# A decoder layer on one core: zeros around the narrow matmuls of maxima, router weights and logits

## The chip, the core and the metric

The kernel runs on one core of a Trainium2 chip. Times are device microseconds (us) from start to end of one execution. TensorE has a matmul queue (PE) and a weight load that overlaps it (PEld); DVE is VectorE, ACT is ScalarE, POOL is GpSimd, SP issues DMAs.

## The reference

Four sequences of 256 tokens with 256 features go through one decoder layer. All weights are float32.

```python
def layernorm(x):                      # eps 1e-5, no affine part
    return (x - mean(x)) / sqrt(var(x) + 1e-5)

# 1. causal self attention: 16 heads of 16, 4 key/value heads, rotary positions
qkv = layernorm(x) @ w_attn            # 256 -> 384
s = rope(q) @ rope(k).T / sqrt(16)     # masked above the diagonal
x = x + rms(softmax(s) @ v @ w_proj)

# 2. cross attention on a context of 256 rows, 16 heads; q and k are RMS-normed
q = rms(layernorm(x) @ q_w + q_b); k = rms(ctx @ k_w + k_b); v = ctx @ v_w + v_b
x = x + softmax(q @ k.T / sqrt(16)) @ v @ o_w + o_b

# 3. feed forward: 8 experts of width 176, 2 per token, and a shared one of 352
p = softmax(layernorm(x) @ gate.T); keep the two largest of 8 per token
x = x + sum_e p[e] * down_e(silu(gate_e(h)) * up_e(h)) + shared(h)
```

The matmuls of the projections are done as three products of a high and a low float32r part; queries, keys and row maxima are split into three bf16 parts.

## The kernel before, in words

Everything of one batch stays in SBUF. Each engine has a list of steps in `PLAN` (lines 41 to 145), written out by hand: `x_m7.2` is the maximum of head 7 of the cross attention of batch 2. An engine works its list strictly in order and waits on semaphores for what another engine owes it. The batches overlap: while batch 0 is in its feed-forward part, batch 1 is in cross attention and batch 3 in self attention. Seven PSUM banks go round in the order `BANKS`; the eighth, `Y`, collects the down projection. At the end only the feed-forward part of batch 3 is left: steps `F` (gate and up product of a chunk of 128 hidden rows), `A` and `D` (down product).

Four kinds of matmul in this list are narrow; the others are full or nearly so (96, 99 or 104 rows or columns count as nearly so here).

- `self_nm` and `x_nm` (`maxima`, L1133 to 1144): the maxima of eight heads, in three bf16 parts, are transposed by a product with the identity. The weights are `mp`, 128 rows and 24 columns (3 x 8); two matmuls for a half of the heads, so four for each attention of each batch. DVE copies the result to `mT` (L896) and SP puts it into three rows of `QT` (L528), from where `self_s` and `x_s` subtract it in the score matmul.
- `gl` (`logits`, L1228): the router's logits come as rows 96 to 103 of the last gate chunk. DVE copies these eight rows to `lgT` (L949, step `lg`), and a product of 8 rows with the identity turns them to 128 tokens x 8.
- `cpt` (`router_out`, L1236): the combine weights `cp`, 128 tokens x 24, are transposed to 24 rows. DVE copies them to `cpT` (L1001).
- `cb` (`weights_of_tokens`, L1244): `cpT` (24 rows) is multiplied with `sel_exp`, 24 x 128 for each of the eleven chunks of the experts, which spreads a token's weight over the hidden rows of its expert. Eleven matmuls for a batch in six steps.

The probabilities times values (`values`, L1169) are narrow too, 17 columns in four places side by side, given by a tile position; they are not touched. The tanh of the gate (`gate_tanh`, L654, ACT) reads the same bank as `lg` does. Step order, bank order and DMA order around all this are given by the lists.

Of the kernel before, what the change touches and what calls it, by code (L numbers as in the profile page):

```python
# [30 lines left out]
SK = SW + 3  # L31
PSLOTS = 5
VW = 32
VC = HD + 1
# [233 lines left out]
def build(nc, a):  # L268
# [6 lines left out]
    with ExitStack() as ctx:  # L275
# [6 lines left out]
        def sig(name, per):  # L282
# [20 lines left out]
        mask_q = sb("mask_q", [P, P], BF16)  # L303
        mask_k = sb("mask_k", [P, P], BF16)
        sel_exp = sb("sel_exp", [3 * E, NEC, P], BF16)
        iota_e = sb("iota_e", [P, E])
# [31 lines left out]
        mx, mr = sb("mx", [P, 3, NH]), sb("mr", [P, TT, NH // 2])  # L338
        mp = sb("mp", [P, 2, TT, 3, NH // 2], BF16)
        mT = sb("mT", [3 * NH // 2, 2, S], BF16)  # L340
# [4 lines left out]
        lgT = stage[:, 0, 2 * S:3 * S]  # L345
        cpT = stage[0:3 * E, 0, 2 * S:2 * S + P].bitcast(BF16)
        flat = stage[:].rearrange("p a n -> p (a n)")
        cb = flat[:, 3 * S:7 * S].rearrange("p (n s) -> p n s", n=2)
        act_p = [sb("act_" + s, [P, 2, S], F32R) for s in "hl"]
        gt = sb("gt", [P, 6, TT, E])  # L350
        gm = sb("gm", [P, 3, TT])
        top, topi, topf = sb("top", [P, TT, 8]), sb("topi", [P, TT, 8], U32), sb("topf", [P, TT, 8])
        cp = sb("cp", [P, TT, 3, E], BF16)

# [6 lines left out]
            sem(n) for n in ("ident_loaded", "rope_loaded", "masks_loaded", "rows_loaded", "sel_loaded"))  # L361
        cross_const, pool_const = sem("cross_const"), sem("pool_const")
        wh_ready, wl_ready = sem("wh_ready"), sem("wl_ready")
# [118 lines left out]
        def move(st, copy, e):  # L482
# [5 lines left out]
            return step  # L488

        def rest(which, e, engine):  # L490
# [68 lines left out]
        def _(e):  # L559
# [10 lines left out]
            def load_masks(b):  # L570
                for dst, name in ((identb, "identb"), (mask_q, "mask_q"), (mask_k, "mask_k")):
                    e.dma_start(dst[:], a[name]).then_inc(masks_loaded, 16)
# [5 lines left out]
            def load_router(b):  # L578
                for dst, name in ((sel_exp, "sel_exp"), (iota_e, "iota_e")):
                    e.dma_start(dst[:], a[name]).then_inc(sel_loaded, 16)  # L580

# [93 lines left out]
            def router_exp(b):  # L675
# [13 lines left out]
                                   lambda b: banks.ready("self_proj", b, 0)),  # L689
                "self_s": exponential("self", S + P), "x_s": exponential("x", 2 * S), "self_y": y_high("self"), "x_y": y_high("x"),  # L690
                "F": gate_tanh, "cb": weights_of_tokens, "A": act_high, "gexp": router_exp})

        @block.gpsimd
        def _(e):
# [54 lines left out]
            def parted(kind):  # L749
# [31 lines left out]
        def _(e):  # L781
# [116 lines left out]

            def values_out(kind):
                def step(b, g):  # L900
                    e.wait_ge(*banks.ready(kind + "_v", b, g))
                    V.tensor_copy(oT[:, g], banks[kind + "_v", b, g][:, 0:S]).then_inc(oT_ready[kind].sem, 1)  # L902
                return step

            def by_head(kind, b, t):
# [41 lines left out]
            def logits(b):  # L947
                e.wait_ge(*banks.ready("F", b, 0))
                V.tensor_copy(lgT[FLAST:FLAST + E, :], banks["F", b, 0][FLAST:FLAST + E, 0:S]).then_inc(lgT_ready.sem, 1)  # L949

            def router(b, k):
# [35 lines left out]
                elif k == 10:  # L987
                    ins = V.tensor_tensor(gt[:, 5], gt[:, 3], gt[:, 2], ALU.mult)
                elif k == 11:
                    ins = V.tensor_copy(cp[:, :, 0], gt[:, 5])  # L990
                elif k == 12:
                    ins = V.tensor_tensor(gt[:, 4], gt[:, 5], cp[:, :, 0], ALU.subtract)
                elif k == 13:
                    ins = V.tensor_copy(cp[:, :, 1], gt[:, 4])
                else:
                    ins = V.tensor_tensor(cp[:, :, 2], gt[:, 4], cp[:, :, 1], ALU.subtract)
                ins.then_inc(gate_step.sem if k < NR - 1 else cp_ready.sem, 1)

            def router_out(b):
                e.wait_ge(*banks.ready("cpt", b, 0))  # L1000
                V.tensor_copy(cpT, banks["cpt", b, 0][0:3 * E, 0:P].bitcast(BF16)).then_inc(cpT_ready.sem, 1)  # L1001

# [18 lines left out]
            def cross_constants(b):  # L1021
                V.memset(V_x[:, :, :, HD:VC], 1.0).then_inc(cross_const, 1)
                e.wait_ge(rows_loaded, 16)
                V.tensor_tensor(rows[:, K_NORM], rows[:, K_NORM], rows[:, Q_NORM], ALU.mult).then_inc(cross_const, 1)

            V.memset(stack_all[:].bitcast(F32), minus_one_twice).then_inc(stack_const, 1)
            program("vector", {
# [6 lines left out]
                "self_nm": maxima_out("self"), "x_nm": maxima_out("x"),  # L1034
                "self_v": values_out("self"), "x_v": values_out("x"), "self_d": denominators("self"), "x_d": denominators("x"),
                "self_o": out_tokens("self"), "x_o": out_tokens("x"), "self_y": y_low("self"), "x_y": y_low("x"),
# [4 lines left out]
        def _(e):  # L1041
# [49 lines left out]
            def unstack(st, which):  # L1091
                _, stk, _, _ = CUT[which]

                def step(b, g):
                    if g == 0:
                        e.wait_ge(*low_ready[which](b, TT))
                    banks.wait_free(e, st, b, g)
                    for h in range(4):
# [4 lines left out]

            def unstack_keys(b):
                if b == 0:
                    e.wait_ge(masks_loaded, 48)
                unstack("self_Tk", "k")(b, 0)

# [37 lines left out]
            def scores(kind):  # L1146
                st = kind + "_s"

                def step(b, h):
# [105 lines left out]
            def down(b, m):  # L1255
# [10 lines left out]
                ins.then_inc(down_done.sem, 1)  # L1266

            program("tensor", {
                "ln0_T": transposed("ln0_T", lambda b: xn_ready[0](b, 1)), "ln1_T": transposed("ln1_T", lambda b: xn_ready[1](b, 1)),
                "ln2_T": transposed("ln2_T", lambda b: xn_ready[2](b, 1)), "qkv": qkv,  # L1270
                "ctx_k": context("ctx_k", W_K, slice(0, D)), "ctx_v": context("ctx_v", W_V, slice(D, 2 * D)),
                "self_Tk": unstack_keys, "self_T": unstack("self_T", "q"), "ctx_T": unstack("ctx_T", "ck"), "x_T": unstack("x_T", "xq"),
                "self_m": self_max, "x_m": x_max, "self_nm": maxima("self"), "x_nm": maxima("x"),
# [63 lines left out]
```

## Time and profile before

| | |
|---|---|
| time, median of 3 runs | 355.44 us (354.49 to 355.71) |
| the profiled execution | 353.3 us, its span 351.5 us |
| PE busy | 313.4 us, 89% of the span, 2868 matmuls |
| DVE, ACT, POOL busy | 242.0, 194.4, 188.6 us |
| mean granted TensorE clock | 0.983 |

The span runs from the first to the last instruction; 1.8 us of the profiled execution lie around it. A matmul's duration in the trace covers its way through the array, and the next one starts long before it ends: two matmuls with a duration of 0.28 us can start 0.12 us apart. So the cost of a matmul in a stream is read from the distance between starts, not from its duration, and a PE shown as 100% busy can hold bubbles.

### The profile page before, as it was taken

How to read it: one execution, taken by the hardware profiler on the slowest of the kernel's cores; microseconds unless marked ns; L12 is line 12 of the kernel's file. 1: busy time of each engine (PE TensorE's matmuls, PEld its weight loads, DVE VectorE, ACT ScalarE, POOL GpSimd, SP SyncE). 2: the span in 40 equal slices, each digit the busy share in tenths (PEclk: the TensorE clock that was granted, in tenths of full speed). 3: DMA queues.
4: the chain of work that ended last, by engine and by line, in shares of the span. 5: the costliest groups of instructions: out<-in, count | busy, mean ns of one | idle time of the engine just before them, and what ended most of it. 6: DMA issues, size and time to landing. Idle time of an engine off the chain costs nothing.

```text
span 351.5 us, 7938 instructions
## 1 busy us (share of the span) xinstructions
PE 313.4 (89%) x2868; PEld 260.9 (74%) x2868; DVE 242.0 (69%) x644; ACT 194.4 (55%) x434; POOL 188.6 (54%) x325
## 2 busy tenths in 40 slices
PE   1489869739888999999999999999999999999994
PEld 0477558526646878666888899779989779998994
DVE  5359569858966969985694899847797725566232
ACT  3362984668575477366727635594641663443351
POOL 4576988957844732513545525545643225553573
PEclk9999999987998999999999999999999999999999
DMA  7223286435232502002050200006200100000000
GB/s 259 100 80 95 68 191 134 136 126 138 74 31 65 134 2 60 3 4 63 2 121 1 62 3 2 33 0 121 63 2 3 34 0 2 2 0 33 1 2 30
DMA packets 40731, 20.03 MB, mean 57 GB/s; under 512 B 33148, under 2 KB 39004, under 8 KB 40692
## 3 DMA queue, kind: packets, MB, share of 16 engines
q1 hardware_dynamic: 39072, 17.35, 19.9%
q10 hardware_dynamic: 1620, 2.17, 2.0%
q8 instruction: 23, 0.38, 0.5%
q14 instruction: 16, 0.13, 0.1%
HBM read 10.40 MB, written 1.05 MB: 33 GB/s over the span
## 4 chain that ended last, share of the span: by engine, by line
PE 72%; DVE 15%; ACT 5%; POOL 4%; issue 3%; DMA 1%; ACTq 0%; POOLq 0%; DVEq 0%
PE bank L1045 31%; PE bank L1264 11%; PE bank L1187 7%; DVE mx L885 4%; PE bank L1129 3%; PE bank L1100 3%; DVE mx L883 3%; ACT prob L640 3%; PE bank L1068 2%; PE bank L1251 2%; PE bank L1164 2%; PE bank L1158 2%; PE bank L1165 1%; PE bank L1199 1%; PE bank L1117 1%
## 5 line engine op out<-in xcount | busy, mean ns | idle before, releaser
L640 ACT ACTIVATE prob<-bank 128x384 f32<-128x384 f32 (+1 forms) x128 | 61.7, 549 | 31.0 <-PE bank L1165 12.1
L747 POOL TENSOR_TENSOR stage<-stage 128x256 f32<-128x256 f32 x44 | 32.3, 737 | 45.5 <-DVE stage L1015 32.0
L741 POOL TENSOR_TENSOR act_l<-stage,act_h 128x256 fp32r<-128x256 f32 (+1 forms) x56 | 41.3, 746 | 27.7 <-ACT act_h L673 27.6
L1010 DVE SCALAR_TENSOR_TENSOR stage<-stage,bank 128x256 f32<-128x256 f32 (+1 forms) x56 | 23.0, 414 | 31.6 <-ACT stage L659 31.0
L673 ACT CAST act_h<-stage 128x256 fp32r<-128x256 f32 (+1 forms) x56 | 22.7, 408 | 38.1 <-PE bank L1264 22.4
L885 DVE TENSOR_REDUCE mx<-bank 128x2 f32<-128x512 f32 x64 | 39.8, 681 | 2.5 <-PE bank L1129 2.5
L659 ACT ACTIVATE stage<-bank 128x256 f32<-128x256 f32 (+1 forms) x56 | 21.6, 386 | 26.5 <-PE bank L1045 16.8
L1264 PE MATMUL bank<-wd_h,act_h 128*128 128x256 f32 (+1 forms) x112 | 34.1, 304 | 1.6 <-POOL act_l L741 1.6
L1045 PE MATMUL bank<-fT_h,wg_h 128*128 128x256 f32 (+1 forms) x112 | 34.4, 307 | 0.6 <-DVE fT_l L816 0.6
L883 DVE TENSOR_REDUCE mx<-bank 128x3 f32<-128x384 f32 x64 | 32.0, 549 | 2.2 <-PE bank L1119 2.0
L1264 PE MATMUL bank<-wd_l,act_h 128*128 128x256 f32 (+1 forms) x112 | 31.6, 282 | 0.0
L1264 PE MATMUL bank<-wd_h,act_l 128*128 128x256 f32 (+1 forms) x112 | 31.5, 281 | 0.0
L1045 PE MATMUL bank<-fT_l,wg_h 128*128 128x256 f32 (+1 forms) x112 | 31.4, 280 | 0.0
L1045 PE MATMUL bank<-fT_h,wg_l 128*128 128x256 f32 (+1 forms) x112 | 31.4, 280 | 0.0
L1045 PE MATMUL bank<-fT_h,wu_l 128*128 128x256 f32 (+1 forms) x112 | 31.3, 279 | 0.0
L1045 PE MATMUL bank<-fT_h,wu_h 128*128 128x256 f32 (+1 forms) x112 | 31.3, 279 | 0.0
L1045 PE MATMUL bank<-fT_l,wu_h 128*128 128x256 f32 (+1 forms) x112 | 31.2, 278 | 0.0
L902 DVE COPY oT<-bank 128x256 f32<-128x256 f32 x32 | 13.5, 421 | 16.4 <-PE bank L1187 15.8
L1045 PEld LDWEIGHTS bank<-fT_h,wg_h 128*128 128x128 f32 (+1 forms) x112 | 20.9, 187 | 4.6 <-issue 4.0
L1264 PEld LDWEIGHTS bank<-wd_h,act_h 128*128 128x128 f32 (+1 forms) x112 | 21.2, 190 | 3.9 <-ACT act_h L673 2.0
L1015 DVE SCALAR_TENSOR_TENSOR stage<-stage,bank 128x256 f32<-128x256 f32 (+1 forms) x56 | 22.6, 414 | 0.9
L1100 PE MATMUL bank<-identb,stack 128*96 128x128 bf16 x144 | 12.6, 246 | 10.5 <-POOL stack L503 5.8
(182 smaller groups left out, 980.8 us busy)
## 6 DMA issues: line engine op xcount, KB each, us to landing
stage<-in_wg SPq DMA_DIRECT2D x4, 442.0 KB, 3.2
stage<-in_wu SPq DMA_DIRECT2D x4, 440.0 KB, 3.5
stage<-in_wd SPq DMA_DIRECT2D x4, 384.0 KB, 3.2
x_res<-in_x SPq DMA_DIRECT2D x4, 256.0 KB, 7.0
rot<-in_ctxT ACTq DMA_DIRECT2D x4, 256.0 KB, 2.9
out<-x_res SPq DMA_DIRECT2D x4, 256.0 KB, 2.1
rows<-in_rows ACTq DMA_DIRECT2D x1, 896.0 KB, 7.7
stage<-in_w_attn SPq DMA_DIRECT2D x1, 384.0 KB, 3.7
```

The lines of the kernel that those rows point to most:

```text
L640: A.activation(prob[:, prob_turn[kind + "_s", b, h], 0:width], banks[kind + "_s", b, h][:, 0:width], ACT.Exp, scale=HD ** -0.5)\
L673: A.copy(act_p[0][0:r, m % 2], act[0:r, m % 2]).then_inc(ah_ready.sem, 1)
L741: L.tensor_tensor(act_p[1][0:r, m % 2], act[0:r, m % 2], act_p[0][0:r, m % 2], ALU.subtract).then_inc(al_ready.sem, 1)
L747: L.tensor_tensor(act[:, n % 2], act[:, n % 2], cb[:, c // 2 % 2, c % 2 * S:(c % 2 + 1) * S], ALU.mult).then_inc(fc_ready.sem, 1)
L883: ins = V.tensor_reduce(mx[:, :, h], ps[:, 0:3 * P].rearrange("p (b k) -> p b k", k=P), AX.X, ALU.max)
L885: ins = V.tensor_reduce(mx[:, 0:TT, h], two(ps[:]), AX.X, ALU.max)
L1010: V.scalar_tensor_tensor(part, part, 1.0, g, ALU.add, ALU.mult).then_inc(fa_ready.sem, 1)
L1015: V.scalar_tensor_tensor(part, part, 0.5, u, ALU.mult, ALU.mult).then_inc(fb_ready.sem, 1)
L1045: ins = e.matmul(out, lhs[i][:, c, lcols], rhs[j][:, c, rcols], start=n == 0, stop=n == len(todo) - 1, skip_group_check=True)
L1100: ins = e.transpose(heads_of(st, b, g)[:, h, tile(t)], stk[:, t, 4 * g + h, :], identb[:])
L1187: ins = e.matmul(o, v, p, start=kt == 0, stop=kt == TT - 1, skip_group_check=True, tile_position=(0, VW * j))
L1264: ins = e.matmul(two(Y[:])[:, t], act_p[ai][0:r, m % 2, tile(t)], wd[wi][0:r, c, :], start=m == 0 and t == 0 and i == 0, stop=m == NCH - 1 ...
```

## The change

`mp` and `cp` get 72 columns instead of 24, `sel_exp` and `cpT` 72 rows instead of 24; what is added is zero, written once by POOL at the start. The logits' product takes rows 0 to 103 instead of 96 to 103, with rows 0 to 103 of eight columns of the identity, so that the gate values above the logits meet zeros. The number of columns that stream through the array is the same in each of these matmuls, and so are the step lists and bank order.

Around it: `lgT` is copied whole (104 rows), and since this writes rows that the tanh's buffer borders on, tanh of the first chunk now waits for this copy instead of for the bank. `gt` moves into the staging buffer. The mask of the self scores is made with `mask_q` as weights and the identity streaming, instead of the identity as weights and `mask_k` streaming, so `mask_k` and its load go. `values_out` is moved to where ACT could use it, and a step `warm` and a memset of `prob` for it are added, but no list has a `warm` step or an ACT `self_v`.

```diff
+WIDE = 72
-        sel_exp = sb("sel_exp", [3 * E, NEC, P], BF16)
+        sel_exp = sb("sel_exp", [WIDE, NEC, P], BF16)
-        mp = sb("mp", [P, 2, TT, 3, NH // 2], BF16)
+        mp_wide = sb("mp", [P, 2, TT, WIDE], BF16)
+        mp = mp_wide[:, :, :, 0:3 * NH // 2].rearrange("p a t (r h) -> p a t r h", r=3)
-        cpT = stage[0:3 * E, 0, 2 * S:2 * S + P].bitcast(BF16)
+        cpT = stage[0:WIDE, 0, 2 * S:2 * S + P].bitcast(BF16)
-        gt = sb("gt", [P, 6, TT, E])
+        gt = stage[:, 0, 2 * S + P:2 * S + P + 6 * TT * E].rearrange("p (k t e) -> p k t e", t=TT, e=E)
+        cp_wide = sb("cp", [P, TT, WIDE], BF16)
...
-                for dst, name in ((identb, "identb"), (mask_q, "mask_q"), (mask_k, "mask_k")):
+                for dst, name in ((identb, "identb"), (mask_q, "mask_q")):
...
+                e.wait_ge(wide_zero, 3)
+                for dst, name in ((sel_exp[0:3 * E], "sel_exp"), (iota_e[:], "iota_e")):
...
-                e.wait_ge(*banks.ready("F", b, n))
+                if n == 0:
+                    e.wait_ge(*lgT_ready(b, 1))
+                else:
+                    e.wait_ge(*banks.ready("F", b, n))
...
+            for wide in (sel_exp, mp_wide, cp_wide):
+                L.memset(wide[:].bitcast(F32), 0.0).then_inc(wide_zero, 1)
...
-                V.tensor_copy(lgT[FLAST:FLAST + E, :], banks["F", b, 0][FLAST:FLAST + E, 0:S]).then_inc(lgT_ready.sem, 1)
+                V.tensor_copy(lgT[0:FLAST + E, :], banks["F", b, 0][0:FLAST + E, 0:S]).then_inc(lgT_ready.sem, 1)
...
+            V.memset(prob[:, 0], 0.0).then_inc(warm_ready, 1)
...
-                    ps = banks[st, b, half][0:3 * NH // 2, 0:S]
+                    ps = banks[st, b, half][0:WIDE, 0:S]
-                        ins = e.matmul(ps[:, tile(t)], mp[:, half, t].rearrange("p r h -> p (r h)"), identb[:], start=True, stop=True,
+                        ins = e.matmul(ps[:, tile(t)], mp_wide[:, half, t], identb[:], start=True, stop=True,
...
-                        e.matmul(diagonal(ps), identb[:], mask_k[:].unsqueeze(1).to_broadcast([P, 2, P]),
+                        e.matmul(diagonal(ps), mask_q[:], identb[:].unsqueeze(1).to_broadcast([P, 2, P]),
...
-                    ins = e.matmul(banks["gl", b, 0][:, t * E:(t + 1) * E], lgT[FLAST:FLAST + E, tile(t)],
-                                   ident[FLAST:FLAST + E, FLAST:FLAST + E], start=True, stop=True, skip_group_check=True)
+                    ins = e.matmul(banks["gl", b, 0][:, t * E:(t + 1) * E], lgT[0:FLAST + E, tile(t)],
+                                   ident[0:FLAST + E, FLAST:FLAST + E], start=True, stop=True, skip_group_check=True)
...
-                    ins = e.transpose(banks["cpt", b, 0][0:3 * E, 0:P].bitcast(BF16)[:, tile(t)],
-                                      cp[:, t].rearrange("p r e -> p (r e)"), identb[:])
+                    ins = e.transpose(banks["cpt", b, 0][0:WIDE, 0:P].bitcast(BF16)[:, tile(t)], cp_wide[:, t], identb[:])
...
+WARM = ()
```

## Rows read from the trace of the kernel before

**Rows 1.** The page: busy time of the engines, and the chain's shares by engine.

```profile
PE 313.4 (89%) x2868; PEld 260.9 (74%) x2868; DVE 242.0 (69%) x644; ACT 194.4 (55%) x434; POOL 188.6 (54%) x325
...
PE 72%; DVE 15%; ACT 5%; POOL 4%; issue 3%; DMA 1%; ACTq 0%; POOLq 0%; DVEq 0%
```

**Rows 2.** Busy by stretch: PE, PEld, DVE, ACT, POOL; then clock, DMA share, GB/s.

```profile
170.00:210.00 40.00, 40.00 (x387) 35.53 (x386) 30.34 (x74) 21.14 (x50) 20.01 (x35) 1.00 0.18 41
...
290.00:345.00 55.00, 54.54 (x446) 51.66 (x444) 27.87 (x85) 22.80 (x57) 30.40 (x44) 1.00 0.02 6
112.00:170.00 58.00, 55.62 (x551) 43.59 (x550) 48.30 (x137) 35.59 (x83) 22.80 (x48) 1.00 0.19 43
0.00:112.00 112.00, 81.80 (x765) 61.45 (x766) 78.24 (x187) 68.89 (x139) 77.31 (x137) 0.95 0.43 116
```

**Rows 3.** Waits of PE from 112 to 352 us: total, times, longest.

```profile
PE bank L1264 <- POOL act_l L741: 1.6, 1, 1.6
```

**Rows 4.** PE in order of time: start us, us; a `cb` step between full matmuls.

```profile
245.00 0.28 PE L1264 MATMUL bank<-wd_h,act_l 128*128 128x256 f32 x1
245.22 0.39 PE L1251 MATMUL bank<-stage,sel_exp 24*128 24x256 bf16 x2
...
245.75 0.28 PE L1045 MATMUL bank<-fT_l,wg_h 128*128 128x256 f32 x1
```

**Rows 5.** PE in order of time: a 96-row bf16 run between full matmuls.

```profile
202.80 0.28 PE L1264 MATMUL bank<-wd_h,act_l 128*128 128x256 f32 x1
202.93 0.83 PE L1129 MATMUL bank<-KT_x,QT 96*128 96x256 bf16 x6
...
203.71 0.29 PE L1264 MATMUL bank<-wd_l,act_h 128*128 128x256 f32 x1
```

**Rows 6.** PE in order of time: an `x_nm` step between full matmuls.

```profile
267.93 0.28 PE L1045 MATMUL bank<-fT_h,wu_l 128*128 128x256 f32 x1
268.13 0.28 PE L1141 MATMUL bank<-identb,mp 128*24 128x128 bf16 x2
...
268.56 0.28 PE L1045 MATMUL bank<-fT_l,wg_h 128*128 128x256 f32 x1
```

**Rows 7.** PE in order of time: transposes of 96 columns between full matmuls.

```profile
253.08 0.28 PE L1045 MATMUL bank<-fT_h,wu_l 128*128 128x256 f32 x1
253.19 0.61 PE L1100 MATMUL bank<-identb,stack 128*96 128x128 bf16 x8
...
253.81 0.28 PE L1264 MATMUL bank<-wd_l,act_h 128*128 128x256 f32 x1
```

**Rows 8.** L1251, L1141, L1240, L1232 alone, 170 to 352 us: PE, PEld; clock, DMA.

```profile
170.00:352.00 182.00, 7.19 (x38) 2.44 (x38) 0.99 0.11 25
170.00:352.00 182.00, 1.41 (x10) 0.52 (x10) 0.99 0.11 25
170.00:352.00 182.00, 0.85 (x6) 0.31 (x6) 0.99 0.11 25
170.00:352.00 182.00, 1.82 (x12) 1.55 (x12) 0.99 0.11 25
```

**Rows 9.** Two lines' instructions: ns min/median/max, first and last start.

```profile
L1251 PEld LDWEIGHTS bank<-stage,sel_exp x44: 90/92/94, 161.9 to 334.5; 24*128 24x128 bf16 x44
L1100 PEld LDWEIGHTS bank<-identb,stack x144: 119/123/204, 19.0 to 254.7; 128*96 128x96 bf16 x144
L1100 PE MATMUL bank<-identb,stack x144: 217/219/342, 19.0 to 254.8; 128*96 128x128 bf16 x144
```

**Rows 10.** DVE in order of time: `lg.3`, and the router after it.

```profile
312.62 0.43 DVE L949 COPY stage<-bank 8x256 f32<-8x256 f32 x1
...
314.40 0.17 DVE L961 TENSOR_REDUCE gm<-bank 128x2 f32<-128x16 f32 x1 [0.45 <-PE bank L1232]
```

**Rows 11.** Span and mean granted clock of the core; then a stretch, as in rows 2.

```profile
core 0: 351.5 us, clock 0.983
...
77.00:84.00 7.00, 4.95 (x32) 3.92 (x32) 5.18 (x10) 6.89 (x17) 3.72 (x6) 0.51 0.52 134
```

More of the change, by code:

```diff
@@ L149 @@
          "1435460123640412365026502645016425031264560310234561034251034621053642051364205136452016")
+WARM = ()
+WARM_FIRST = 3
 def tokens(engine):
@@ L303, in build @@
         mask_q = sb("mask_q", [P, P], BF16)
-        mask_k = sb("mask_k", [P, P], BF16)
-        sel_exp = sb("sel_exp", [3 * E, NEC, P], BF16)
+        sel_exp = sb("sel_exp", [WIDE, NEC, P], BF16)
         iota_e = sb("iota_e", [P, E])
@@ L349, in build @@
         act_p = [sb("act_" + s, [P, 2, S], F32R) for s in "hl"]
-        gt = sb("gt", [P, 6, TT, E])
+        gt = stage[:, 0, 2 * S + P:2 * S + P + 6 * TT * E].rearrange("p (k t e) -> p k t e", t=TT, e=E)
         gm = sb("gm", [P, 3, TT])
         top, topi, topf = sb("top", [P, TT, 8]), sb("topi", [P, TT, 8], U32), sb("topf", [P, TT, 8])
-        cp = sb("cp", [P, TT, 3, E], BF16)
+        cp_wide = sb("cp", [P, TT, WIDE], BF16)
+        cp = cp_wide[:, :, 0:3 * E].rearrange("p t (r e) -> p t r e", r=3)
         bank = [ctx.enter_context(nc.psum_tensor(f"bank{i}", [P, 512], F32)) for i in range(8)]
@@ L361, in build @@
             sem(n) for n in ("ident_loaded", "rope_loaded", "masks_loaded", "rows_loaded", "sel_loaded"))
-        cross_const, pool_const = sem("cross_const"), sem("pool_const")
+        cross_const, pool_const, warm_ready, wide_zero = sem("cross_const"), sem("pool_const"), sem("warm_ready"), sem("wide_zero")
         wh_ready, wl_ready = sem("wh_ready"), sem("wl_ready")
@@ L488, in move, with values_out, step @@
             return step
+        def values_out(kind, copy, e):
+            def step(b, g):
+                e.wait_ge(*banks.ready(kind + "_v", b, g))
+                copy(oT[:, g], banks[kind + "_v", b, g][:, 0:S]).then_inc(oT_ready[kind].sem, 1)
+            return step
         def rest(which, e, engine):
@@ L578, in load_router @@
             def load_router(b):
-                for dst, name in ((sel_exp, "sel_exp"), (iota_e, "iota_e")):
-                    e.dma_start(dst[:], a[name]).then_inc(sel_loaded, 16)
+                e.wait_ge(wide_zero, 3)
+                for dst, name in ((sel_exp[0:3 * E], "sel_exp"), (iota_e[:], "iota_e")):
+                    e.dma_start(dst, a[name]).then_inc(sel_loaded, 16)
             def context_high(b):
@@ L690, in _ @@
                 "self_s": exponential("self", S + P), "x_s": exponential("x", 2 * S), "self_y": y_high("self"), "x_y": y_high("x"),
+                "self_v": values_out("self", A.copy, e), "x_v": values_out("x", A.copy, e),
                 "F": gate_tanh, "cb": weights_of_tokens, "A": act_high, "gexp": router_exp})
@@ L772, in _ @@
             e.wait_ge(pool_const, 3)
+            e.wait_ge(wide_zero, 3)
             program("gpsimd", {
@@ L897, in maxima_out @@
                 return step
[L899 to L903, printed above, removed]
             def by_head(kind, b, t):
@@ L989, in router @@
                 elif k == 11:
+                    if b == 0:
+                        e.wait_ge(wide_zero, 3)
                     ins = V.tensor_copy(cp[:, :, 0], gt[:, 5])
@@ L1000, in router_out @@
                 e.wait_ge(*banks.ready("cpt", b, 0))
-                V.tensor_copy(cpT, banks["cpt", b, 0][0:3 * E, 0:P].bitcast(BF16)).then_inc(cpT_ready.sem, 1)
+                V.tensor_copy(cpT, banks["cpt", b, 0][0:WIDE, 0:P].bitcast(BF16)).then_inc(cpT_ready.sem, 1)
             def gated(b, n):
@@ L1034, in _ @@
                 "self_nm": maxima_out("self"), "x_nm": maxima_out("x"),
-                "self_v": values_out("self"), "x_v": values_out("x"), "self_d": denominators("self"), "x_d": denominators("x"),
+                "self_v": values_out("self", V.tensor_copy, e), "x_v": values_out("x", V.tensor_copy, e), "self_d": denominators("self"), "x_d": denominators("x"),
                 "self_o": out_tokens("self"), "x_o": out_tokens("x"), "self_y": y_low("self"), "x_y": y_low("x"),
@@ L1096, in step @@
                         e.wait_ge(*low_ready[which](b, TT))
+                    if b == 0 and g == 0:
+                        e.wait_ge(masks_loaded, 32)
                     banks.wait_free(e, st, b, g)
@@ L1102, in unstack @@
                 return step
[L1104 to L1107, printed above, removed]
             def self_max(b, h):
@@ L1138, in step @@
                     banks.wait_free(e, st, b, half)
-                    ps = banks[st, b, half][0:3 * NH // 2, 0:S]
+                    if b == 0 and half == 0:
+                        e.wait_ge(wide_zero, 3)
+                    ps = banks[st, b, half][0:WIDE, 0:S]
                     for t in range(TT):
-                        ins = e.matmul(ps[:, tile(t)], mp[:, half, t].rearrange("p r h -> p (r h)"), identb[:], start=True, stop=True,
+                        ins = e.matmul(ps[:, tile(t)], mp_wide[:, half, t], identb[:], start=True, stop=True,
                                        skip_group_check=True)
@@ L1266, in down, with warm @@
                 ins.then_inc(down_done.sem, 1)
+            def warm(b, n):
+                if n == 0:
+                    e.wait_ge(warm_ready, 1)
+                nothing = prob[:, 0].bitcast(BF16)
+                lhs, rhs = (nothing[:, 0:P], nothing[:, 0:2 * S]) if n < WARM_FIRST else (identb[:], identb[:].unsqueeze(1).to_broadcast([P, 4, P]))
+                for _ in range(WARM[n]):
+                    e.matmul(Y[:], lhs, rhs, start=True, stop=True, skip_group_check=True)
             program("tensor", {
+                "warm": warm,
                 "ln0_T": transposed("ln0_T", lambda b: xn_ready[0](b, 1)), "ln1_T": transposed("ln1_T", lambda b: xn_ready[1](b, 1)),
@@ L1271, in _ @@
                 "ctx_k": context("ctx_k", W_K, slice(0, D)), "ctx_v": context("ctx_v", W_V, slice(D, 2 * D)),
-                "self_Tk": unstack_keys, "self_T": unstack("self_T", "q"), "ctx_T": unstack("ctx_T", "ck"), "x_T": unstack("x_T", "xq"),
+                "self_Tk": lambda b: unstack("self_Tk", "k")(b, 0), "self_T": unstack("self_T", "q"), "ctx_T": unstack("ctx_T", "ck"), "x_T": unstack("x_T", "xq"),
                 "self_m": self_max, "x_m": x_max, "self_nm": maxima("self"), "x_nm": maxima("x"),
```

## The prediction

> **What bounds the kernel now.** I read the page's busy times and the chain of waits first. PE is busy for 313.4 of 351.5 us and carries 72% of the chain, DVE 15% [rows 1]: the number to move is PE's. The busy times by stretch then split the span. Up to 112 us PE is busy for 81.8 of 112 us and POOL and DVE take turns with it; from 112 to 170 for 55.6 of 58; from 170 us on without a break, 40.00 of 40 and 54.5 of 55, with DVE at 30.3 of 40 and at 27.9 of 55 [rows 2]. The waits say the same: from 112 us to the end the longest total is 1.6 us, one wait for the low part of an activation [rows 3]. So after 170 us nearly every tenth taken out of PE's stream moves the end.
>
> But "busy" is an overlap of pipelined matmuls and hides bubbles, so the view that decides is PE in order of time, read by distances between starts.
>
> **What a narrow matmul costs there.** Take a `cb` step of two matmuls with 24 rows. From the start of the full matmul ahead of it to the start of the second full one behind it are 245.75 - 245.00 = 0.75 us [rows 4]. The nearest passage without a narrow shape is six bf16 matmuls of 96 rows with the same 256 columns, in the same surroundings: 203.71 - 202.80 = 0.91 us for six; their own pitch is (0.83 - 0.28)/5 = 0.11 us, so two would take 0.91 - 4 x 0.11 = 0.47 us [rows 5]. The `cb` step pays 0.28 us too much, though its own two are as close together ((0.39 - 0.28) = 0.11 us). The excess is at the borders: 0.22 instead of 0.13 us on entry, so 0.09, and 0.19 behind it.
>
> The same for the maxima, 24 columns: 268.56 - 267.93 = 0.63 us for two [rows 6], against eight transposes of 96 columns in 253.81 - 253.08 = 0.73 us, whose pitch is (0.61 - 0.22)/7 = 0.056 us; two would take 0.73 - 6 x 0.056 = 0.39 us [rows 7, 9]. Excess 0.24 us.
>
> So what is paid for is not the narrow matmul but the change from a whole-array matmul to a narrow one and back, and 96 rows or 96 columns don't pay it. After the change these four kinds have 72 or 104 rows or columns. 104 is above the 96 that the trace shows; 72 is between 24, which pays, and 96, which doesn't. I take it to behave as 96, the nearer one, and keep "as 24" for the range.
>
> The Trainium skill bears on the 72. Its page "TensorEngine Tiling (Array Packing)", section "Tiling Modes", lists arrays of 32, 64 or 128 rows and columns, and "Key Properties" says that changing the mode drains TensorE. By it 72 fits only the whole array and the sum below is full; without it 72 could be either. That no row has a width between 24 and 96 stands.
>
> **The sum.** Matmuls of the four kinds after 170 us: 38, 10, 6 and 12 [rows 8]. By the list they form 18 `cb` steps, 5 of maxima (two each), 3 `cpt` (two each) and 3 `gl` (four each).
> - `cb`: 14 stand between whole-array matmuls, 14 x 0.28 = 3.9 us. Three come straight after the values (17 columns, not changed), and one after `cpt` and a wait, so their entry stays paid and they save the exit: 4 x 0.19 = 0.8 us.
> - maxima: 5 x 0.24 = 1.2 us.
> - `gl`: no matmul of eight columns and all rows is in the trace; entry and exit as for `cb`, 3 x 0.28 = 0.8 us; bounds 0 and 0.9.
> - `cpt`: one has values behind it, and now a border that it didn't have; three together 0.3 us, between -0.1 and 0.7.
>
> Together 7.0 us of PE's stream after 170 us. PE has hardly another wait there, but DVE is at three quarters and in places where it does `x_m` it is nearly level with PE; some of what PE gains it will then wait. I pass on four fifths, 5.6 us; ends: a half, 3.5 us, and all, 7.0 us.
>
> From 112 to 170 us there are nine such steps (the counts of all, less those above and the seven maxima steps before 112). With entry and exit as above but three neighbours being values or each other, about 1.5 us of stream; PE is busy 55.6 of 58 us, but DVE 48.3 [rows 2]; half of it, 0.7 us, between 0 and 1.5. Before 112 us: seven maxima steps, PE a quarter idle and three of them next to values, where widening moves the border instead of removing it: 0.1 us, between -0.3 and 0.7.
>
> **What is added.**
> - Weight loads: with 24 rows 92 ns, with 96 columns 123 ns [rows 9]. 72 columns: 92 + 48/72 x 31 = 113 ns, an estimate from these two rows; 40 loads x 21 ns = 0.8 us more of the load engine. The transposes run 56 ns apart with loads of 123 ns [rows 7, 9], so loads are hidden: 0, at most 0.8 us. The skill's page "TensorE: Matmul & The Clock Gate", section "LDWEIGHTS", speaks against the change here: a load's time goes with its columns. By it 40 x 48/1.2 ns = 1.9 us would be added to loads (an estimate by that page), and if they were exposed the gain would be smaller by that; the 0.056 us pitch says they are not. Rows 24 to 72 cost nothing more: `cb`'s pitch of 0.11 us is that of 96 rows.
> - Copies of 104 or 72 partitions instead of 8 or 24: same elements in each partition; 0.43 us stays [rows 10].
> - tanh of the first chunk now waits for that copy, four times 0.43 us later. At the end of the run, `lg.3` ends at 313.05, tanh would end at 313.5, and DVE's two gate steps would end 0.43 us later; behind them DVE idles 0.45 us anyway for the `gl` product [rows 10]. That cover is just enough; without it 0.4 us. In the other three ACT idles before its next step. Cost 0, at most 0.4 us for each.
> - Start: a memset of 512 elements on DVE, three on POOL, one DMA issue less on ACT. They lie where these engines wait for the first x from HBM: 0. Without that cover, a copy of 256 elements takes 0.43 us [rows 10], so 512 at most 0.9 us.
> - The mask with weights and stream exchanged: same shapes, 0.
>
> **The clock.** It is at its lower level, 1.2 GHz (0.51 granted), from 77 to 84 us; the mean over the span is 0.983, so 0.017 x 351.5 = 6.0 us of full clock are missing in all [rows 11]. PE had waited ahead of that stretch (it is busy 4.95 of 7 us even in it), for a chain of DVE and ACT that the change doesn't touch. I take no change: 0, with -6.0 us and, for one more such stretch, +3.5 us as ends.
>
> **Total.** 5.6 + 0.7 + 0.1 = 6.4, less 0.2 for the added parts: 6.2 us. The profiled execution would go from 353.3 (span 351.5) to 347.1 us. It is 2.1 us below the median of 355.44; against that, 349.2 us, a ratio of 0.983.
>
> **Rivals.**
> - *Nothing of it works*: 72 counts as narrow and pays the borders as 24 does; only `gl` gains, 0.8 us at most, and 355.0 us result. For: no width between is shown. Against: the choice of arrays above. Chance 0.06.
> - *PE gains, others take it*: DVE and POOL become the bound behind `x_m` and in the last feed-forward part, where the 1.6 us wait for POOL's `act_l` [rows 3] grows. A third of 8.6 us (7.0 + 1.5 + 0.1), 352.6 us. For: DVE 30 of 40. Against: after 170 us POOL, ACT and DVE each have a quarter or more of these stretches free [rows 2]. Chance 0.13.
> - *The clock goes up too*: widened work keeps it at 2.4 GHz. Half of the 6.0 us more, 346.2 us. Against: the waits ahead of the slow stretch stay. Chance 0.05.
> - *Slower: the loads come out*. In the narrow mode a load can overlap the matmul of another part of the array; as whole-array ones each of the 44 + 32 + 8 + 16 widened matmuls waits for its own load. 44 x 92 + 40 x 113 + 16 x 123 ns = 10.5 us by rows 9 and the 113 ns above, against 8.6 saved: 1.9 us slower, 357.3 us. It decides from 86 ns exposed per matmul. Against: runs of 96 rows show none of it. Chance 0.04.
> - The forecast holds 0.72 by itself.
>
> A measurement of this kernel tells 0.3%, 1.07 us, from no change. Faster by more: forecast, the second and third rival, less tails, 0.87. Within: the first rival and a bit, 0.08. Slower: 0.05. The range: half the gain passed on (352.5) and one clock stretch more bring 353.5 at the top; all of it passed on (8.6 us), 346.8, and some clock, 346.2, at the bottom.
>
> **What would show it.** Right: in the trace after, `cb` between full matmuls takes 0.47 us instead of 0.75, entry 0.13; the widened maxima 0.39 us. PE's busy time falls less than the span; its waits after 112 us grow by 1 to 2 us. DVE's idle before the router's first step is near 0. Wrong: the passage still takes 0.75 us (first rival); passages shorter but PE waiting 5 us or more after 170 us (second); pitch within `cb` above 0.2 us (fourth); another pattern of low clock.

## The result, and the profile after

| | before | after |
|---|---|---|
| median of 6 runs each, us | 355.57 (354.49 to 356.94) | 351.04 (349.30 to 352.33) |
| ratio, 95% interval | | 0.9868 (0.9833 to 0.9903) |
| the profiled execution, us (span) | 353.3 (351.5) | 350.1 (348.3) |
| granted clock, mean over its span | 0.983 | 0.969 |

The change gains 4.5 us by the medians; 6.2 were forecast, a ratio of 0.983, which lies just below the measured interval. The page after, with the lines that answer to [rows 1] (busy time; the chain's shares by engine):

```profile
PE 306.8 (88%) x2868; PEld 263.7 (76%) x2868; DVE 242.6 (70%) x645; ACT 193.5 (56%) x434; POOL 189.5 (54%) x328
...
PE 64%; DVE 17%; POOL 6%; DMA 4%; ACT 3%; issue 3%; SPq 1%; ACTq 0%; POOLq 0%; DVEq 0%
```

PE has as many matmuls as before and is busy 6.6 us less, yet the span is only 3.2 us shorter; the prediction had it the other way round, PE's busy time falling less than the span. On the chain DMA has gone from 1% to 4%: something near a load is new.

First the passages that the prediction named. PE after, in order of time; columns as in [rows 4]. First a `cb` step between full matmuls, then the maxima, then the logits:

```profile
245.80 0.28 PE L1281 MATMUL bank<-wd_h,act_l 128*128 128x256 f32 x1
245.92 0.39 PE L1268 MATMUL bank<-stage,sel_exp 72*128 72x256 bf16 x2
...
246.28 0.28 PE L1063 MATMUL bank<-fT_l,wg_h 128*128 128x256 f32 x1
...
267.92 0.28 PE L1063 MATMUL bank<-fT_h,wu_l 128*128 128x256 f32 x1
268.04 0.27 PE L1159 MATMUL bank<-identb,mp 128*72 128x128 bf16 x2
...
268.32 0.28 PE L1063 MATMUL bank<-fT_l,wg_h 128*128 128x256 f32 x1
...
272.29 0.27 PE L1183 MATMUL bank<-QT,KT_x 99*128 99x256 bf16 x1
272.40 0.51 PE L1250 MATMUL bank<-ident,stage 104*128 104x8 f32 x4
```

`cb`: 246.28 - 245.80 = 0.48 us where it was 0.75 [rows 4]; entry 0.12 us where it was 0.22. Maxima: 268.32 - 267.92 = 0.40 us where it was 0.63 [rows 6]. The logits begin 0.11 us after the matmul ahead of them. 72 and 104 behave as 96.

Then where the time comes from. The order on PE is the same in both kernels, so the start of the same matmul can be read in both. Before, at the first projection and at the start of an output projection:

```profile
9.46 0.66 PE L1045 MATMUL bank<-wqkv_h,xT_h 128*128 128x384 f32 x1 [1.49 <-DVE xT_l L816]
...
178.96 0.36 PE L1045 MATMUL bank<-wo_h,xT_h 128*128 128x256 f32 x1
```

After, the same two, and the matmul ahead of the eight transposes of [rows 7]; in brackets the idle time before it and what ended that:

```profile
11.99 0.66 PE L1063 MATMUL bank<-wqkv_h,xT_h 128*128 128x384 f32 x1 [3.26 <-DVE xT_l L837]
...
181.91 0.36 PE L1063 MATMUL bank<-wo_h,xT_h 128*128 128x256 f32 x1
...
253.51 0.28 PE L1063 MATMUL bank<-fT_h,wu_l 128*128 128x256 f32 x1
```

| matmul | before | after | after stands |
|---|---|---|---|
| first projection | 9.46 | 11.99 | 2.53 later |
| output projection | 178.96 | 181.91 | 2.95 later |
| ahead of the `cb` step [rows 4] | 245.00 | 245.80 | 0.80 later |
| ahead of the transposes [rows 7] | 253.08 | 253.51 | 0.43 later |
| ahead of the maxima [rows 6] | 267.93 | 267.92 | level |
| end of the span | 351.5 | 348.3 | 3.2 earlier |

From the output projection on the changed kernel gains 2.95 + 3.2 = 6.15 us, step by step. It begins with a debt of 2.53 us, made in the first 12 us, where the prediction had put 0. VectorE and GpSimd after, in that place:

```profile
6.06 1.50 DVE L829 TENSOR_SCALAR xn<-x_res,mv,rstd 128x256 f32<-128x256 f32 x2 [1.19 <-POOL rstd L735]
6.42 2.00 POOL L719 TENSOR_TENSOR wqkv_l<-stage,wqkv_h 128x384 fp32r<-128x384 f32 x2 [0.39 <-ACT wqkv_h L577]
...
10.23 0.75 DVE L816 BATCH_NORM_STATS2 bn<-x_res 128x6 f32<-128x256 f32 x2 [2.67 <-DMA x_res<-in_x]
...
11.19 0.66 DVE L837 TENSOR_TENSOR xT_l<-bank,xT_h 128x512 fp32r<-128x512 f32 x1
```

Before, the same lines read:

```profile
6.06 0.73 DVE L808 TENSOR_SCALAR xn<-x_res,mv,rstd 128x256 f32<-128x256 f32 x2 [1.16 <-POOL rstd L717]
6.87 1.95 POOL L701 TENSOR_TENSOR wqkv_l<-stage,wqkv_h 128x384 fp32r<-128x384 f32 x2 [0.85 <-ACT wqkv_h L564]
7.45 0.76 DVE L795 BATCH_NORM_STATS2 bn<-x_res 128x6 f32<-128x256 f32 x2 [0.65 <-DMA x_res<-in_x]
...
8.62 0.69 DVE L816 TENSOR_TENSOR xT_l<-bank,xT_h 128x512 fp32r<-128x512 f32 x1
```

Two things differ. The statistics of the second x (`ln0s.1`) start at 10.23 instead of 7.45 us, behind a wait for its load; `xT_l`, on which the first projection waits, stands behind them in VectorE's list. And the two `xn` tiles take 1.50 instead of 0.73 us, while GpSimd's low part of the first weight starts at 6.42 instead of 6.87. The only edit near is the load of `mask_k` that ScalarE no longer issues. The two issues of the `rows` load (896 KB), before and after:

```profile
3.11 0.45 ACTq L575 DMA_DIRECT2D rows<-in_rows  x1
```

```profile
2.64 0.45 ACTq L588 DMA_DIRECT2D rows<-in_rows  x1
```

It goes out 0.47 us earlier. The second x (256 KB, SyncE's queue, the same 16 DMA engines) is issued ahead of it in both kernels, at 2.25 and 2.26 us, but from issue to landing it now takes 7.9 us instead of 5.2. ScalarE's cast of the weight, behind the same issues, starts at 5.51 instead of 5.96 us.

### The profile page after: what moved, and what is told of

Same layout as the page of the kernel before. It is cut to its first block, busy times and chain, and to the rows that moved or that the text cites. A ratio compares the mean times of both kernels' runs of the same rounds, so it can differ in the third digit from the quotient of the medians.

```text
span 348.3 us, 7943 instructions
## 1 busy us (share of the span) xinstructions
PE 306.8 (88%) x2868; PEld 263.7 (76%) x2868; DVE 242.6 (70%) x645; ACT 193.5 (56%) x434; POOL 189.5 (54%) x328
## 4 chain that ended last, share of the span: by engine, by line
PE 64%; DVE 17%; POOL 6%; DMA 4%; ACT 3%; issue 3%; SPq 1%; ACTq 0%; POOLq 0%; DVEq 0%
PE bank L1063 26%; PE bank L1281 10%; PE bank L1205 6%; DVE mx L904 5%; PE bank L1120 4%; DVE mx L906 3%; PE bank L1145 3%; DMA x_res<-in_x 2%; PE bank L1182 2%; PE bank L1183 2%; PE bank L1217 2%; ACT prob L654 2%; PE bank L1268 2%; PE bank L1176 1%; PE bank L1086 1%
## 5 line engine op out<-in xcount | busy, mean ns | idle before, releaser
L1120 PE MATMUL bank<-identb,stack 128*96 128x128 bf16 x144 | 13.9, 262 | 10.5 <-POOL stack L516 5.8
```

Of the source, the lines that this page charges most:

```text
L1120: ins = e.transpose(heads_of(st, b, g)[:, h, tile(t)], stk[:, t, 4 * g + h, :], identb[:])
```

## Experiments

Ratios are each to the kernel before, measured beside it (355.43, 356.28 and 355.96 us in the three groups). The theory: the time is at the borders between the whole array and a part of it, and the start's debt comes from the earlier issues. Rivals: the debt is something else that widening does (the memsets, the wait for them); a width up to 96 works for another reason than the border.

**1. The start's debt.** `mask_k` loaded again, into a buffer idle at that time and read by nothing; all else as changed:

```diff
-for dst, name in ((identb, "identb"), (mask_q, "mask_q")):
-    e.dma_start(dst[:], a[name]).then_inc(masks_loaded, 16)
+for dst, name in ((identb[:], "identb"), (mask_q[:], "mask_q"), (prob[:, 1, 0:P // 2].bitcast(BF16), "mask_k")):
+    e.dma_start(dst, a[name]).then_inc(masks_loaded, 16)
...
-e.wait_ge(masks_loaded, 32)
+e.wait_ge(masks_loaded, 48)
```

> The changed kernel with the load of mask_k put back among ScalarE's first loads (into a part of prob that is free then, nobody reads it), so that the broadcast load of rows is issued as late as before. Theory A (the earlier load of rows holds up the second load of x, and VectorE's xT_l stands behind the statistics that wait for it: the first projection began at 11.99 instead of 9.46 us): the projection starts near 9.5 us again and the time falls by 2 to 2.5 us under the changed kernel, ratio to before near 0.980. Theory B (where the second x lands varies from run to run in both kernels, whatever the order): ratio as the changed kernel's, 0.987.

Measured: 349.23 us, ratio 0.9828 (0.9810 to 0.9846). VectorE and GpSimd, and PE's first projection:

```profile
6.12 0.73 DVE L829 TENSOR_SCALAR xn<-x_res,mv,rstd 128x256 f32<-128x256 f32 x2 [1.19 <-POOL rstd L735]
6.88 1.95 POOL L719 TENSOR_TENSOR wqkv_l<-stage,wqkv_h 128x384 fp32r<-128x384 f32 x2 [0.80 <-ACT wqkv_h L577]
8.01 0.75 DVE L816 BATCH_NORM_STATS2 bn<-x_res 128x6 f32<-128x256 f32 x2 [1.16 <-DMA x_res<-in_x]
...
9.77 0.66 PE L1063 MATMUL bank<-wqkv_h,xT_h 128*128 128x384 f32 x1 [1.75 <-DVE xT_l L837]
```

One load more and the first projection is 2.2 us earlier, though not quite at 9.5; the widened kernel, rid of most of its debt, gains 6.1 us. The time fell less than expected: 0.0040 of the ratio, 1.4 us, where 2 to 2.5 us were expected, and the interval overlaps that of the changed kernel. What the debt costs in time is shown by the next two experiments.

**2. The removed load alone.** In the kernel before, `mask_k`'s load and buffer go and the mask is made with weights and stream exchanged; nothing is widened:

```diff
-for dst, name in ((identb, "identb"), (mask_q, "mask_q"), (mask_k, "mask_k")):
+for dst, name in ((identb, "identb"), (mask_q, "mask_q")):
...
-e.matmul(diagonal(ps), identb[:], mask_k[:].unsqueeze(1).to_broadcast([P, 2, P]),
+e.matmul(diagonal(ps), mask_q[:], identb[:].unsqueeze(1).to_broadcast([P, 2, P]),
```

> The kernel before with only the mask's weights and stream exchanged and the load of mask_k left out; nothing is widened. Theory A: the start loses 2.5 us, ratio to before 1.007. Theory B: no difference, 1.000.

Measured: 357.73 us, ratio 1.0064 (1.0048 to 1.0080), 2.3 us slower than before. VectorE, then PE:

```profile
9.77 0.75 DVE L794 BATCH_NORM_STATS2 bn<-x_res 128x6 f32<-128x256 f32 x2 [2.22 <-DMA x_res<-in_x]
...
11.53 0.66 PE L1044 MATMUL bank<-wqkv_h,xT_h 128*128 128x384 f32 x1 [2.81 <-DVE xT_l L815]
```

The debt is there without memsets or widening, 11.53 - 9.46 = 2.07 us of the 2.53. The rest is no work of theirs either: with all of them in, the statistics start at 9.79 us in experiment 4 and at 10.23 in the changed kernel, against 9.77 here. The rival falls. It also prices the widening: from here to the changed kernel the ratio falls by 1.0064 - 0.9868 = 0.0196, about 7.0 us (by the two intervals within 1.4 us or so).

**3. `xT_l` ahead of the second x.** One exchange in VectorE's list:

```diff
-ln0s.0 ln0n.0 ln0s.1 ln0_T.0 qkv0.0
+ln0s.0 ln0n.0 ln0_T.0 ln0s.1 qkv0.0
```

> The changed kernel with VectorE's ln0_T.0 put ahead of ln0s.1 in its list, so that the low part of the first x no longer stands behind statistics that wait for the second x. Theory A: the first projection starts near 10 us even if the second x lands at 10.2 us, ratio to before 0.980 (2.5 us under the changed kernel). Theory B: the cover is gained in the runs where x lands late, 1 us or so on average, 0.984. If neither: the start isn't on the path, 0.987.

Measured: 348.65 us, ratio 0.9809 (0.9792 to 0.9826). `xT_l` starts at 9.38 and the projection at 10.22, 1.77 us earlier than in the changed kernel; the `xn` tiles still take 1.50 us. So the late load acts through the order of the list. 10.22 - 9.46 = 0.76 us of debt are left, as much as `xn` takes longer (1.50 - 0.73 = 0.77).

**4. Where the border lies.** The padding ends at 64 instead of 72; logits unchanged at 104:

```diff
-WIDE = 72
+WIDE = 64
```

> The changed kernel with 64 instead of 72 rows or columns for maxima, combine weights and their expansion (the logits keep their 104 rows). Theory M (what is paid is a change between the whole array and a part of it, and 64 is still a part): a step of two expansions between full matmuls takes 0.75 us as with 24, and the time goes back by most of the gain, about 5 us over the changed kernel, ratio to before near 1.00. Rival W (the width itself, by load or rows, is what matters, and 64 is nearly 72): passage 0.47 us and ratio 0.987.

Measured: 357.06 us, ratio 1.0038 (1.0013 to 1.0063). PE, a `cb` step:

```profile
249.95 0.28 PE L1281 MATMUL bank<-wd_h,act_l 128*128 128x256 f32 x1
250.16 0.39 PE L1268 MATMUL bank<-stage,sel_exp 64*128 64x256 bf16 x2
...
250.70 0.28 PE L1063 MATMUL bank<-fT_l,wg_h 128*128 128x256 f32 x1
```

0.75 us with 64 rows, as with 24 [rows 4]; 0.48 with 72. The maxima, where the width counts in columns, do the same:

```profile
272.86 0.28 PE L1063 MATMUL bank<-fT_h,wu_l 128*128 128x256 f32 x1
273.06 0.30 PE L1159 MATMUL bank<-identb,mp 128*64 128x128 bf16 x2
...
273.51 0.28 PE L1063 MATMUL bank<-fT_l,wg_h 128*128 128x256 f32 x1
```

273.51 - 272.86 = 0.65 us with 64 columns, 0.63 with 24 [rows 6], 0.40 with 72. Eight rows or columns of zeros more are worth 0.0170 of the ratio, about 6.0 us. 64 pays for the change of shape and 72 doesn't (no width between was tried): the first rival of the prediction falls, and it is the border that is paid for, not the few rows. By "TensorEngine Tiling (Array Packing)" of the Trainium skill, sections "Tiling Modes" and "Key Properties", the array is split by 32, 64 or 128, and a change of mode drains TensorE; the passages of 0.75 and 0.48 us agree.

**5. The kinds one by one**, on the kernel of 3. First the maxima narrow again (24 columns instead of 72):

```diff
-ps = banks[st, b, half][0:WIDE, 0:S]
+ps = banks[st, b, half][0:3 * NH // 2, 0:S]
```

> The changed kernel with VectorE's ln0_T.0 ahead of ln0s.1 (0.9809 of before, in an earlier run), and the maxima again with 24 columns; combine weights, their expansion and logits stay wide. Theory M (each border between whole array and a part costs, added up step by step): 16 steps of maxima; after 170 us 1.2 us of PE's stream, before that under 0.6 us: 1.2 to 1.8 us slower than with all wide, ratio to before 0.9845 to 0.986. Rival R (only expansions and logits carry the gain, since maxima wait for other engines): 0.981.

Then the router's `cpt` and `cb` narrow again (24 instead of 72; the copy of `cpT` too):

```diff
-sel_exp[:, i, :], cpT, start=True
+sel_exp[0:3 * E, i, :], cpT[0:3 * E], start=True
```

> The same base, with combine weights and their expansion again at 24 columns and rows; maxima and logits stay wide. Theory M: 24 expansion steps and 4 transposes, 14 x 0.28 + 4 x 0.19 + 0.3 us after 170 us (5.0 us) and 0.6 us before it, all but passed on whole: 4.5 to 5.5 us slower than with all wide, ratio to before 0.994 to 0.997. Rival P (other engines take a part of what PE gains, a half): 2.5 us, 0.988.

Measured: 351.36 us, 0.9848 (0.9822 to 0.9873), and 354.21 us, 0.9945 (0.9923 to 0.9966). Against 3 that is 0.0039, 1.4 us, for the maxima, and 0.0136, 4.8 us, for the router. The router's interval is clear of that of 3; the maxima's overlaps it slightly, so that share is less sure. Together they are 6.2 of the 7.0 us of experiment 2: the kinds add up within the noise, and the router's border carries most. The rest, 0.8 us, would be the logits' share. From experiment 2 to 4, where of the widened kinds only the logits have more than 64, the ratio falls by 0.0026, 0.9 us: the same size, though the two intervals overlap. In the traces before and after, the three stretches of logits behind 170 us are together 0.7 us shorter.

**6. The tanh that waits for the wider copy**, on the kernel of 3. Tanh waits for its bank again; only the eight rows of logits are copied, so rows 0 to 95 of the operand are other finite numbers:

```diff
-if n == 0:
-    e.wait_ge(*lgT_ready(b, 1))
-else:
-    e.wait_ge(*banks.ready("F", b, n))
+e.wait_ge(*banks.ready("F", b, n))
```

> The same base, with only the eight rows of logits copied and the tanh of the first chunk waiting for its bank as in the kernel before; rows 0 to 95 of lgT then hold other finite numbers, which meet zeros. Theory H (the wait of the tanh for the copy is hidden, as the prediction has it): ratio as the base, 0.981. Rival T (it costs up to 0.4 us four times): up to 1.6 us faster, 0.976.

Measured: 348.90 us, 0.9802 (0.9777 to 0.9828), against 0.9809 of 3: the wait costs nothing that can be told. The rival's full 1.6 us (0.976) lie outside the interval; a cost of some tenths can't be excluded. Tanh ahead of the full copy of 104 partitions wasn't tried.

**7. The other part of the debt.** On the kernel of 3, `rows` is issued behind the router's and the first weight's steps in ScalarE's list:

```diff
-masks.0 rope.0 rows.0 router.0 W0.0 ln0_T.0
+masks.0 rope.0 router.0 W0.0 rows.0 ln0_T.0
```

> The same base, and ScalarE's broadcast load of rows moved behind the router's loads and the first weight copy. Theory A: the second x lands at about 7.5 us or before, the first projection starts near 9.5 us instead of 10.2, ratio to before 0.979 or 0.7 us under the base. Rival: rows are then late for the constants that VectorE makes from them, or the first x was all that mattered: 0.981 or above.

Measured: 350.11 us, 0.9831 (0.9809 to 0.9853), no faster than 3: by the medians slower, though the intervals overlap. VectorE and GpSimd, then PE:

```profile
5.98 1.99 POOL L719 TENSOR_TENSOR wqkv_l<-stage,wqkv_h 128x384 fp32r<-128x384 f32 x2
6.06 2.07 DVE L829 TENSOR_SCALAR xn<-x_res,mv,rstd 128x256 f32<-128x256 f32 x2 [1.19 <-POOL rstd L735]
...
10.55 0.74 DVE L816 BATCH_NORM_STATS2 bn<-x_res 128x6 f32<-128x256 f32 x2
...
10.78 0.66 PE L1063 MATMUL bank<-wqkv_h,xT_h 128*128 128x384 f32 x1 [1.49 <-DVE xT_l L837]
```

The second x is there in time now: from issue to landing it takes 4.4 us, where it took 7.9 in the changed kernel, so it is the `rows` load that held it up. But the cast of the weight moved up to 5.03, GpSimd begins at 5.98, and now both `xn` tiles are late: 2.07 us. My expectation looked at the load alone and missed. It suggests that GpSimd's `wqkv_l` holds VectorE's `xn` back. Tested by making the first `wqkv_l` wait for `xn`, alone on the changed kernel, on 3, and with the later `rows`; and 1 and 3 together without that wait:

```diff
+if n == 0:
+    e.wait_ge(*xn_ready[0](0, 1))
```

> The changed kernel with nothing but the wait of GpSimd's first weight step for xn. Theory: xn takes 0.73 us, but the second x still lands at 9.8 to 10.2 us and VectorE's xT_l stands behind its statistics, so the first projection starts at 11.5 to 12.0 us as in the changed kernel, ratio 0.986 to 0.987. Rival (the late x is itself a result of GpSimd's and VectorE's collision): projection near 9.5 us, 0.980.

> The changed kernel with VectorE's ln0_T.0 ahead of ln0s.1, and GpSimd's first weight step waiting until VectorE has normalized the first x. Theory L (an early GpSimd step holds up VectorE's second half of xn: 1.50 us for the two instead of 0.73): xn takes 0.73 us, the first projection starts at 9.4 to 9.5 us instead of 10.2, and the time falls by 0.5 to 0.8 us under the same kernel without the wait (0.981): 0.979. Rival D (0.7 us at the start is lost in later waits): projection early, ratio 0.981.

> As the kernel in which GpSimd's first weight step waits for xn, with ScalarE's broadcast load of rows behind the first weight copy. Without the wait this order gave 0.983 and 2.07 us for xn. Theory L: xn 0.73 us, projection at 9.4 us, and at most as fast as the one with rows early: 0.978 to 0.980. Rival: rows late costs something of its own, 0.982.

> The changed kernel with the load of mask_k put back among ScalarE's first loads, so that the first weight copy is as late as before, and ln0_T.0 ahead of ln0s.1. By both causes of the late start the projection starts at 9.4 to 9.5 us, and the ratio is that of the kernel in which GpSimd waits instead, 0.979. If the late start had a third cause in the changed kernel, it stays above 9.8 us.

| kernel | `xn`, us | 2nd statistics | first projection | median | ratio (95%) |
|---|---|---|---|---|---|
| changed | 1.50 | 10.23, waits | 11.99 | 351.04 | 0.9868 (0.9833 to 0.9903) |
| wait for `xn` alone | 0.73 | 10.17, waits | 11.93 | 350.16 | 0.9841 (0.9811 to 0.9872) |
| 3 | 1.50 | 9.99 | 10.22 | 348.65 | 0.9809 (0.9792 to 0.9826) |
| 3, wait for `xn` | 0.73 | 10.16, waits | 9.51 | 348.92 | 0.9794 (0.9767 to 0.9821) |
| 3, later `rows` | 2.07 | 10.55 | 10.78 | 350.11 | 0.9831 (0.9809 to 0.9853) |
| 3, later `rows`, wait for `xn` | 0.73 | 9.26 | 9.49 | 348.01 | 0.9780 (0.9752 to 0.9808) |
| 1 and 3 | 0.73 | 9.24 | 9.47 | 348.62 | 0.9790 (0.9763 to 0.9817) |

With the wait `xn` takes 0.73 us in every case, so it is GpSimd that held it; with the wait alone the statistics still wait for the load, so the late load is no result of that. One cure leaves the other cause standing; that the wait alone comes out 0.0027 under the changed kernel is within the two intervals. With the later `rows`, the wait takes the ratio from 0.9831 to 0.9780, and there the intervals are apart. VectorE and GpSimd of the sixth kernel:

```profile
6.09 0.73 DVE L831 TENSOR_SCALAR xn<-x_res,mv,rstd 128x256 f32<-128x256 f32 x2 [1.19 <-POOL rstd L737]
6.91 1.95 POOL L721 TENSOR_TENSOR wqkv_l<-stage,wqkv_h 128x384 fp32r<-128x384 f32 x2 [0.85 <-DVE xn L831]
...
8.65 0.69 DVE L839 TENSOR_TENSOR xT_l<-bank,xT_h 128x512 fp32r<-128x512 f32 x1 [1.82 <-ACT xT_h L613]
9.26 0.74 DVE L818 BATCH_NORM_STATS2 bn<-x_res 128x6 f32<-128x256 f32 x2
```

It has the lowest median, 348.01 us, 3.0 us under the changed kernel and about 8 under the kernel before beside it. Its interval overlaps those of the other kernels of the table with `xT_l` ahead, though, all but the one with later `rows` and no wait: what is shown is that a kernel with both causes out beats both kernels, not which of the ways is best.

## Why the prediction was right, and where it missed

- **The passages** (0.47 and 0.39 us forecast): 0.48 and 0.40. 72 as 96: right, and by experiment 4 the reason too. Where the values stand ahead of a `cb` step, entry stayed at 0.31 us and only the exit got shorter, by 0.19, as forecast.
- **The sum after 170 us** (7.0 us of stream, four fifths passed on): read like [rows 4] and added up, the narrow stretches after 170 us are 6.6 us shorter, a little less than forecast. 6.15 us came through from the output projection to the end, 0.5 more than the 5.6: the share passed on was over nine tenths, not four fifths. The two misses partly cancel. PE's waits after 112 us were to grow by 1 to 2 us; their totals grew from 4.0 to 5.3 us. The longest is that of [rows 3], with the same 1.6 us. PE's waits after, from 112 us on (total, times, longest), the first four:

```profile
PE bank L1281 <- POOL act_l L759: 1.6, 1, 1.6
PE bank L1205 <- ACT prob L654: 0.8, 4, 0.2
PE bank L1145 <- DVE mx L906: 0.6, 3, 0.2
PE bank L1063 <- DVE fT_l L837: 0.6, 1, 0.6
```

- **Up to 170 us** (0.7 + 0.1 us): not seen in this pair, where the debt grows from 2.53 to 2.95 us between the two projections. The stream did get shorter, by 0.9 us from 112 to 170 us (1.5 forecast) and by 0.6 before. The clock differs there (below), so this pair doesn't tell how much of it came through.
- **Loads** (113 ns for 72 columns, hidden): the instructions of two lines in the trace after; ns min/median/max.

```profile
L1159 PEld LDWEIGHTS bank<-identb,mp x32: 109/111/183, 33.0 to 274.2; 128*72 128x72 bf16 x32
L1268 PEld LDWEIGHTS bank<-stage,sel_exp x44: 95/98/101, 165.3 to 331.5; 72*128 72x128 bf16 x44
```

111 ns. For `cb` 98 ns instead of the 92 of [rows 9], which I had put at no more. With a `cb` passage of 0.48 us both are hidden; the slower rival is out. The side estimate in this term has a slip: 40 x 48/1.2 ns are 1.6 us, not 1.9; no other number hangs on it.
- **The tanh** (0, cover just enough): right. Its idle time moved ahead of it, and the router's first step no longer waits. ScalarE and VectorE after, in order of time:

```profile
310.65 0.42 DVE L964 COPY stage<-bank 104x256 f32<-104x256 f32 x1
311.10 0.38 ACT L676 ACTIVATE stage<-bank 96x256 f32<-96x256 f32 x1 [1.28 <-DVE stage L964]
311.51 0.42 DVE L1027 SCALAR_TENSOR_TENSOR stage<-stage,bank 96x256 f32<-96x256 f32 x1 [0.45 <-ACT stage L676]
...
312.30 0.16 DVE L976 TENSOR_REDUCE gm<-bank 128x2 f32<-128x16 f32 x1
```

- **The start** (cost 0, "they lie where these engines wait for the first x", at most 0.9 us): this is the step that failed. It measured 2.5 us in the trace and 2.3 us by experiment 2. I priced the instructions added and counted "one DMA issue less" as nothing or a gain. What matters was what stood behind that issue: a load of 896 KB that went out 0.47 us earlier, and a cast that released GpSimd earlier. The row for it could have been looked up before: `ln0s.1` waited for the second x even then, and it ended only just ahead of `xT_l` (8.49 and 8.62 us), so nearly any delay of that load went straight to the first projection. With the load put back (experiment 1) the ratio is 0.9828, where 0.983 was forecast. That the changed kernel still lies in the range stated is owed to its width: no term of it held a miss of this size at the start.
- **The clock** (no change): in the profiled pair it isn't so, and another pattern of low clock was one of the signs of being wrong. 0.031 x 348.3 = 10.8 us of full clock are missing after, against 6.0 [rows 11]. Four stretches, columns as in [rows 2]:

```profile
19.00:27.00 8.00, 5.46 (x50) 5.29 (x51) 3.15 (x6) 4.97 (x11) 5.79 (x11) 0.57 0.23 66
50.00:54.00 4.00, 4.00 (x34) 3.83 (x32) 2.64 (x6) 1.03 (x2) 3.98 (x4) 0.57 0.79 159
81.00:88.00 7.00, 4.72 (x31) 3.76 (x32) 5.18 (x11) 6.90 (x17) 3.49 (x6) 0.52 0.52 134
152.00:157.00 5.00, 4.50 (x38) 2.75 (x38) 3.92 (x13) 3.05 (x7) 1.56 (x5) 0.66 0.01 2
```

The one at 81 is that of [rows 11], 4 us later, as the waits ahead of it stayed. Over the profiled executions of the thirteen changed kernels the mean clock lies between 0.959 and 0.985, with no order by what was changed. The kernel before by itself lies between 0.966 and 0.985 over 39 executions, with a median of 0.971; the changed kernel's six have a median of 0.968. So this difference goes with the execution and not with the change, and the 0.983 of the profiled one before was near the top. What starts a stretch such as that at 152 us wasn't tested.
- **The range**: its top is added up wrongly. 352.5 and one more clock stretch of 3.5 us are 356.0, not 353.5; the measured 351.04 lies inside either.

In sum: 2.3 to 2.5 us of start that were not foreseen, less the 0.5 us more that came through, are about the 1.8 us between forecast and median. The runs say the same without a trace: 7.0 us for the widening and 2.3 against it leave 4.7, and 4.5 were measured.

## What to carry to other kernels

When TensorE is the bound, read distances between starts where the shape changes between more than 64 and up to 64 rows or columns: a change there and back cost 0.23 to 0.27 us here (0.63 to 0.40, 0.75 to 0.48), and zeros up to 72 took it away. Where the neighbour is narrow itself, only its own side is saved. Price a removed instruction as carefully as an added one: list what is queued behind it, above all large loads, and which engine is released earlier. A step that waits for a load and stands in a list ahead of one on the path makes a delay of the load count; exchanging the two gave 2.1 us here (0.9868 to 0.9809).

## What the hardware showed beyond that

- A load of 896 KB issued 0.47 us earlier delayed the statistics of a load of 256 KB on another queue by 2.8 us (7.45 to 10.23), though that load's issue, at 2.26 us, was still ahead of it (2.64).
- Two VectorE `TENSOR_SCALAR` of 256 elements took 0.73 us alone, 1.50 when GpSimd's `TENSOR_TENSOR` began at 6.42 us, by the trace within 0.03 us of the second one's start, and 2.07 when it began ahead of both (5.98 and 6.06). Alone each takes 0.41 us; the one held up took 1.17, and the two of the last case 1.07 each, while a GpSimd instruction takes 1.0. So each that was held waited, it seems, for most of one GpSimd instruction. The Trainium skill, "SBUF — State Buffer", section "SBUF: two separate sides", says that these two engines share a port pair, that an instruction that needs it (a GpSimd one, or a VectorE one in a mode that uses both ports) holds it for its whole length, and that the other is blocked; the three durations agree. That this `TENSOR_SCALAR` runs in such a mode no run here shows.
